# Folding stage of a decoder layer: split queries and values, their low parts around the last norm, and another dot-product instruction

**Trace summary.** How to read it: one execution, slowest core, us unless ns; L and a number is a source line. 1 busy time by engine, 2 the same in 40 slices (tenths; PEclk the granted TensorE clock), 3 DMA queues, 4 the chain that set the end, 5 groups by cost and what they waited for, 6 DMA issues and landing times. The chain is left out here.

```text
span 780.8 us, 12128 instructions
## 1 busy us (share of the span) xinstructions
PE 736.1 (94%) x4305; PEld 387.3 (50%) x4305; DVE 617.0 (79%) x1106; ACT 424.1 (54%) x883; POOL 152.8 (20%) x171
## 2 busy tenths in 40 slices
PE   7874898999999999999999999989899999999996
PEld 5442242333332333323232322248659999999986
DVE  4899799899989999999999970037746788888886
ACT  1454263677656667667676689952233333333354
POOL 2566000000000000000000000003224555565521
PEclk9997597899999999999999999999999999999999
DMA  7699341021000000000090000030002122222103
GB/s 215 176 250 277 62 123 28 15 69 28 28 1 2 1 2 2 1 1 1 6 309 2 1 2 1 1 118 2 0 1 69 64 78 84 84 84 84 42 1 108
DMA packets 27152, 47.32 MB, mean 61 GB/s; under 512 B 6112, under 2 KB 23008, under 8 KB 26336
## 3 DMA queue, kind: packets, MB, share of 16 engines
q1 hardware_dynamic: 25184, 43.94, 18.8%
q10 hardware_dynamic: 1920, 2.75, 1.2%
HBM read 38.16 MB, written 8.39 MB: 60 GB/s over the span
## 5 line engine op out<-in xcount | busy, mean ns | idle before, releaser
L640 ACT ACTIVATE probs<-psum 128x512 f32<-128x512 f32 (+3 forms) x640 | 289.1, 545 | 144.1 <-PE psum L751 143.5
L538 DVE TENSOR_REDUCE part_max<-psum 128x1 f32<-128x512 f32 (+3 forms) x560 | 338.4, 668 | 23.5 <-PE psum L728 16.8
L728 PE MATMUL psum<-k_stack,q_stack 96*128 96x512 bf16 (+4 forms) x640 | 197.1, 366 | 14.9 <-DVE psum L522 11.5
L751 PE MATMUL psum<-q_stack,k_stack 98*128 98x512 bf16 (+4 forms) x640 | 180.5, 355 | 1.6 <-DMA q_stack<-shift 1.4
L763 PE MATMUL psum<-probs,v_all 128*17 128x512 f32 (+3 forms) x1280 | 148.4, 536 | 0.0
L728 PEld LDWEIGHTS psum<-k_stack,q_stack 96*128 96x128 bf16 (+1 forms) x640 | 53.0, 99 | 181.0 <-DVE part_max L538 136.8
L751 PEld LDWEIGHTS psum<-q_stack,k_stack 98*128 98x128 bf16 (+1 forms) x640 | 60.4, 99 | 68.4 <-ACT probs L640 27.6
L931 POOL MEMSET eps<- 128x4 f32 x1 | 0.1, 103 | 441.3 <-POOLq L323 441.3
L1608 PE MATMUL psum<-ctx_part,qc_part 128*128 128x402 f32 x384 | 77.2, 350 | 1.8 <-PEq L916 1.8
L1698 PE MATMUL psum<-v_parts,p_part 128*128 128x512 f32 (+3 forms) x416 | 77.3, 342 | 0.0
L1608 PEld LDWEIGHTS psum<-ctx_part,qc_part 128*128 128x128 f32 x384 | 69.6, 189 | 3.3 <-issue 2.6
(11 more groups left out here) (165 smaller groups left out, 670.3 us busy)
## 6 DMA issues: line engine op xcount, KB each, us to landing
mask<-in_mask SPq DMA_DIRECT2D x16, 800.5 KB, 4.3
pieces<-k_stack SPq DMA_DIRECT2D x24, 256.0 KB, 5.0
q_stack<-pieces SPq DMA_DIRECT2D x24, 256.0 KB, 4.3
k_stack<-pieces SPq DMA_DIRECT2D x24, 256.0 KB, 4.7
x_sb<-in_x SPq DMA_DIRECT2D x4, 512.0 KB, 8.9
out<-x_sb SPq DMA_DIRECT2D x8, 256.0 KB, 2.8
q_stack<-in_ctxT SPq DMA_DIRECT2D x1, 1601.0 KB, 11.0
probs<-in_cos ACTq DMA_DIRECT2D x4, 256.0 KB
```

Source lines behind the costliest of these rows:

```text
L538: nc.vector.tensor_reduce(part_max[:, h:h + m, r, c:c + 1], src, axis=AX_X, op=ALU.max).then_inc(m_read, 1)
L640: nc.scalar.activation(probs[:, s % 2, h, col:BLK], s_bank[h][:, col:BLK], ACT.Exp, scale=ATTN_SCALE).then_inc(exp_done, 1)
L728: last = nc.tensor.matmul(out, q_stack[b][0:rows, g * G + h, r * P:(r + 1) * P], k_stack[c][0:rows, g * G + h, 0:keys], start=True, stop=True)
L751: nc.tensor.matmul(s_bank[h][:, col:BLK], k_stack[s // TPB][0:rows, g * G + h, (s % TPB) * P:(s % TPB + 1) * P], q_stack[b][0:rows, g * G ...
```

**Timings so far.**

- median of 3 runs: 781.27 us (779.21 to 783.09)
- profiled execution: 782.55 us, span 780.8 us
- granted TensorE clock, mean: 0.965 of full speed
- busy: PE, DVE, ACT, POOL: 94%, 79%, 54%, 20% of the span
- folding stage: about 519 to 584 us of the span

**Reference program.**

```python
x = x + self_attention(layernorm(x))                       # 2048 x 256, 16 heads
Q = q @ Wq.T + bq; K = k @ Wk.T + bk; V = v @ Wv.T + bv    # q = layernorm(x); k = v = ctx, 1601 x 256; width 1024
e = where(mask == 0, -2**15, einsum('bsd,btd->bst', Q, K) / sqrt(1024))
x = x + softmax(e) @ V @ Wo.T + bo
x = x + ffn(layernorm(x))                                  # ternary weight, clipped input
```

**Change tried.** Both operands of the query and the value products are now cut into a high and a low float32r part, and each product becomes three (high by high, high by low, low by high). ScalarE writes the high parts, as `cut` and `cut_weight` steps in its own order `ACT_ORDER`; VectorE subtracts to get the low parts. VectorE's loop ends one block earlier; then come the low parts of `w_qk` and of block 0, the last block's add and norm, the low parts of `w_vo` and of block 1, and, between the low parts of the values, those of blocks 2 and 3. The dot products are `scalar_tensor_tensor` with an accumulated output in place of `tensor_tensor_reduce`, and their constant is moved into `fill_base`.

```diff
-    w_vo, ones = keep["w_vo"], keep["ones"]
+    w_vo, w_vo_parts, ones = keep["w_vo"], keep["w_vo_parts"], keep["ones"]
+    fill_base = sb("fill_base", [P, 1])
+    w_qk_parts = [sb(f"w_qk{n}", [P, EC, E], F32R) for n in range(2)]
+    x2_parts = [sb(f"x2_part{n}", [P, 2, EC, BLK], F32R) for n in range(2)]
...
@@ -912,6 +920,13 @@
              ("output", 3), ("norm", 2), ("job", 5), ("query", 0), ("sum", 0), ("value", 0),
              ("norm", 3), ("value", 1), ("query", 1), ("value", 2), ("query", 2), ("value", 3), ("query", 3)]
     in_n = [step for step in ORDER if step[0] in ("norm", "query")]
+    cut_behind = {("job", 3): ("cut_weight", 0), ("norm", 1): ("cut", 0), ("norm", 2): ("cut", 1),
+                  ("job", 5): ("cut_weight", 1), ("query", 0): ("cut", 2), ("query", 1): ("cut", 3)}
+    ACT_ORDER = []
+    for step in ORDER:
+        ACT_ORDER.append(step)
+        if step in cut_behind:
+            ACT_ORDER.append(cut_behind[step])
 
     with nc.Block() as block:
 
@@ -985,12 +1000,12 @@
                 for k in range(TPB):
                     dve.wait_ge(xn_ready, tb * TPB + k + 1)
                     dve.wait_ge(dot_done, tb * TPB + k)
-                    nc.vector.tensor_tensor_reduce(out=dump[:, :], in0=xn[:, k, :], in1=row_w[:, 0:E], scale=1.0,
-                                                   scalar=row_w[:, E:E + 1], op0=ALU.mult, op1=ALU.add,
+                    nc.vector.scalar_tensor_tensor(out=dump[:, :], in0=xn[:, k, :], scalar=1.0, in1=row_w[:, 0:E],
+                                                   op0=ALU.mult, op1=ALU.mult,
                                                    accum_out=dots[:, k:k + 1]).then_inc(dot_done, 1)
 
                 dve.wait_ge(dot_done, tb * TPB + TPB)
-                nc.vector.tensor_scalar(row_fill[:, bass.ds(tb * TPB, TPB)], dots[:, :], -1.0, X_FILL,
+                nc.vector.tensor_scalar(row_fill[:, bass.ds(tb * TPB, TPB)], dots[:, :], -1.0, fill_base[:, :],
                                         ALU.mult, ALU.add).then_inc(fill_done, 1)
 
 
@@ -1009,10 +1024,33 @@
             dve.wait_ge(b_o_loaded, 16)
             nc.vector.tensor_tensor(row_b[:, :], w_bank[0][:, 0:E], b_o[:, :], ALU.add).then_inc(row_done, 1)
             dve.wait_ge(row_done, 1)
+            nc.vector.tensor_scalar(fill_base[:, :], row_w[:, E:E + 1], -1.0, X_FILL,
+                                    ALU.mult, ALU.add).then_inc(base_done, 1)
+            dve.wait_ge(base_done, 1)
             norm(0)
-            with dve.Fori(1, NB) as tb:
+            with dve.Fori(1, NB - 1) as tb:
                 add(tb)
                 norm(tb)
+
+            def lower_weight(n):
+                whole, (high, low) = ((w_qk, w_qk_parts), (w_vo, w_vo_parts))[n]
+                dve.wait_ge(w_high, n + 1)
+                nc.vector.tensor_tensor(low[:, :, :], whole[:, :, :], high[:, :, :].bitcast(F32),
+                                        ALU.subtract).then_inc(w_low, 1)
+
+            def lower_norm(tb):
+                dve.wait_ge(x2_high, tb + 1)
+                if tb >= 2:
+                    dve.wait_ge(n_ready, in_n.index(("query", tb - 2)) * EC + EC)
+                nc.vector.tensor_tensor(x2_parts[1][:, tb % 2, :, :], x2_t[:, :, tb, :],
+                                        x2_parts[0][:, tb % 2, :, :].bitcast(F32), ALU.subtract).then_inc(x2_low, 1)
+
+            lower_weight(0)
+            lower_norm(0)
+            add(NB - 1)
+            norm(NB - 1)
+            lower_weight(1)
+            lower_norm(1)
 
             dve.wait_ge(abs_everywhere, 1)
             nc.vector.tensor_scalar(keep["beta"][:, :], sum_at, 1.0 / (E * E), None, ALU.mult).then_inc(limit_done, 1)
@@ -1027,6 +1065,8 @@
             nc.vector.tensor_tensor(keep["minus_w"][:, :, :], ffn_w[:, :, :], above[:, :, :],
                                     ALU.subtract).then_inc(tern_step, 1)
             for n in range(V_EARLY):
+                if n in (1, 2):
+                    lower_norm(n + 1)
                 j = V_JOBS[n][0]
                 dve.wait_ge(v_high, n + 1)
                 nc.vector.tensor_tensor(v_parts[:, j:j + 2, 1, :], v_bank[n].rearrange("p (m e) -> p m e", m=2),
@@ -1070,6 +1110,17 @@
                         nc.scalar.activation(qc_parts[0][:, h, :, :], x2_t[:, :, 0, h * P:(h + 1) * P],
                                              ACT.Copy).then_inc(qc_high, 1)
 
+            def cut_weight(n):
+                act.wait_ge(w_copied, 2 * n + 2)
+                whole, (high, _) = ((w_qk, w_qk_parts), (w_vo, w_vo_parts))[n]
+                nc.scalar.activation(high[:, :, :], whole[:, :, :], ACT.Copy).then_inc(w_high, 1)
+
+            def cut_norm(tb):
+                act.wait_ge(n_copied, in_n.index(("norm", tb)) * EC + EC)
+                if tb >= 2:
+                    act.wait_ge(n_ready, in_n.index(("query", tb - 2)) * EC + EC)
+                nc.scalar.activation(x2_parts[0][:, tb % 2, :, :], x2_t[:, :, tb, :], ACT.Copy).then_inc(x2_high, 1)
+
             def value(n):
                 j = V_JOBS[n][0]
                 act.wait_ge(v_ready, n + 1)
@@ -1078,10 +1129,11 @@
 
             for c in range(EC):
                 nc.scalar.activation(ctx_parts[0][:, c, 0:S2], ctx_t[:, c, :], ACT.Copy).then_inc(ctx_high, 1)
-            steps = {"turn": turn_attn, "norm": turn_norm, "query": query, "value": value,
+            steps = {"turn": turn_attn, "norm": turn_norm, "query": query, "value": value, "cut": cut_norm,
+                     "cut_weight": cut_weight,
                      "job": take,
                      "output": lambda tb: None, "sum": lambda n: None}
-            for what, n in ORDER:
+            for what, n in ACT_ORDER:
                 steps[what](n)
 
         @block.tensor
@@ -1157,11 +1209,14 @@
             def query(tb):
 
                 pe.wait_ge(n_copied, in_n.index(("query", tb)) * EC)
-                pe.wait_ge(w_copied, 2)
+                pe.wait_ge(w_low, 1)
+                pe.wait_ge(x2_low, tb + 1)
                 for c in range(EC):
                     for k in range(EC):
-                        last = nc.tensor.matmul(n_bank[c], w_qk[:, k, c * P:(c + 1) * P], x2_t[:, k, tb, :],
-                                                start=k == 0, stop=k == EC - 1)
+                        for w, r in ((0, 0), (0, 1), (1, 0)):
+                            last = nc.tensor.matmul(n_bank[c], w_qk_parts[w][:, k, c * P:(c + 1) * P],
+                                                    x2_parts[r][:, tb % 2, k, :],
+                                                    start=k == w == r == 0, stop=k == w == 1)
                     last.then_inc(n_ready, 1)
 
             def total(_):
@@ -1172,13 +1227,16 @@
                 nc.tensor.matmul(sum_at, ones[:, :], abs_sum[:, :], start=True, stop=True).then_inc(abs_everywhere, 1)
 
             def value(n):
-                pe.wait_ge(w_copied, 4)
+                pe.wait_ge(w_low, 2)
+                pe.wait_ge(ctx_low, EC)
                 pe.wait_ge(a_copied, NB * EC)
                 pe.wait_ge(x_added, NB * 2)
                 for m, j in enumerate(V_JOBS[n]):
                     for k in range(EC):
-                        last = nc.tensor.matmul(v_bank[n][:, m * E:(m + 1) * E], ctx_t[:, k, j * P:(j + 1) * P],
-                                                keep["w_vo"][:, k, :], start=k == 0, stop=k == EC - 1)
+                        for r, w in ((0, 0), (0, 1), (1, 0)):
+                            last = nc.tensor.matmul(v_bank[n][:, m * E:(m + 1) * E],
+                                                    ctx_parts[r][:, k, j * P:(j + 1) * P], w_vo_parts[w][:, k, :],
+                                                    start=k == w == r == 0, stop=k == r == 1)
                 last.then_inc(v_ready, 1)
 
             steps = {"turn": turn, "output": output, "norm": normed, "query": query, "job": job, "sum": total,
@@ -1704,9 +1762,11 @@
             for n in range(V_EARLY, len(V_JOBS)):
                 for m, j in enumerate(V_JOBS[n]):
                     for k in range(EC):
-                        last = nc.tensor.matmul(v_bank[n][0:keys_of(j), m * E:(m + 1) * E],
-                                                ctx_t[:, k, j * P:j * P + keys_of(j)], w_vo[:, k, :],
-                                                start=k == 0, stop=k == EC - 1)
+                        for r, w in ((0, 0), (0, 1), (1, 0)):
+                            last = nc.tensor.matmul(v_bank[n][0:keys_of(j), m * E:(m + 1) * E],
+                                                    ctx_parts[r][:, k, j * P:j * P + keys_of(j)],
+                                                    w_vo_parts[w][:, k, :],
+                                                    start=k == w == r == 0, stop=k == r == 1)
                 last.then_inc(v_ready, 1)
             pairs(pe, body)
 
```

More of the change, by code:

```diff
@@ L896, in fold @@
     row_done = sem("row_done")
+    base_done = sem("base_done")
+    w_high = sem("w_high")
```

(6 more changed lines are left out.)

**Effect.** Slower: a run takes 1.1% more time than it did.

The changed kernel takes 789.41 us in the median of 4 runs (788.11 to 791.10), the kernel before 780.84 us in its 4. The ratio is 1.0108, with a 95% interval of 1.0081 to 1.0136, that is 6.3 to 10.6 us. The profiled executions stand 5.8 us apart (788.32 against 782.55 us).

A forecast was written before the change was run, and what follows sets the result against it. VectorE paces the folding stage, whose end moves the kernel's end: the value weight's low part at 573.8 us plus 15.1 us of TensorE work gives 588.9 against 582.75, 6.1 us later; forecast 787.2 us, range 784.2 to 789.6.

The forecast's parts named there:

- The wait: End of folding stage: first value product waits for the value weight's low part, done at 573.8; TensorE idle some 9 us.
- The pace of the stage: Folding stage: VectorE sets the pace, norm by norm; a later stage end moves the kernel's end.
- The dot products: Each norm: one of four stands behind GpSimd's bias addition, 2.34 us; the three-operand instruction is expected to stand as long.
- The last norm's end: VectorE: low parts of first weight and block, 0.7 and 1.3 us, move it from 571.06 to 573.1 us.
- The tail: TensorE after the wait: four value jobs 5.6, transposes 1.1, three query blocks 8.4, together 15.1 us, ending at 588.9.
- a value job of twelve is 1.4 us: Value products on TensorE: twelve 256-column passes at 0.117 us each make one job of 1.4 us.
- The strongest way to no loss: Folding norms: only the special instruction stands; each norm loses 1.9 us of standing, kernel 781.8 us; within 0.5%: chance 0.16.

**Why the prediction was right, and which terms were off.**

The main cause of the measured loss: the first value product on TensorE waits for the low part of the value weight, and VectorE writes that part only behind the last norm with its four dot products. TensorE stood 8.35 us there, and its stretch from the second block's transposes to the first score grew from 56.84 to 63.69 us. With that one subtraction moved ahead of the last block's add, the kernel took 785.27 us, against 789.41 for the change and 781.24 for the kernel before beside it; with the other low parts moved ahead as well it took 780.39 us, a ratio to before of 0.9991 (0.9962 to 1.0020).

- **The wait.** The prediction had TensorE idle for some 9 us ahead of the first value product; it was 8.35 us. It had the later end of the stage move the end of the kernel; from the first score on the kernel took 196.3 us before and 196.0 after. It forecast 787.2 us, and the kernel took 789.41, 0.2 us below the top of the range (784.2 to 789.6); the stage was forecast 6.1 us longer and its stretch grew by 6.85 in the profiled pair.
- **A wait that was not named.** The first query block, ahead of the value product, stood 1.68 us for the low part of block 0. It cost nothing on top here, because the value product behind it had to wait for VectorE in any case.
- **The pace of the stage.** The prediction had VectorE set it, norm by norm. Before, TensorE stood for VectorE's last two norms, 2.2 us together, and 0.6 us for an add, and it was busy for 52.2 of the stretch's 56.8 us. With shorter dot products alone it stood 2.0 us for these norms, and its stretch was not shorter (57.05 us); so VectorE held TensorE up by little, and that step holds in part only.
- **The dot products.** Forecast: the three-operand instruction, with two SBUF inputs, stands behind GpSimd's bias addition as long as the special one. It did, 2.42 us against 2.34, and put alone into the kernel before it left the time as it was (ratio 0.9998, 0.9970 to 1.0026). SBUF — State Buffer, a page of the Trainium skill, says under "Who interferes with whom" that a VectorE instruction with two SBUF inputs contends with a GpSimd instruction that reads SBUF, and under "Summary: rules for kernel authors" that the second one to issue fully blocks until the first finishes. The trace agrees that the second one stands: the dot product that started 0.19 us after GpSimd's addition (566.81 against 566.62) ended at 569.23, 0.27 us after GpSimd's 568.96. These 0.27 us are less than the 0.42 us of a dot product alone, so not all of its time came behind the addition.
- **The last norm's end: forecast too late.** The low parts ahead of the last norm were priced at 0.7 + 1.3 = 2.0 us, so that the last norm's VectorE work would end that much later. Counted from the second block's transposes on, it ended at 44.45 us against 43.39 before, 1.06 us later. The two subtractions hold up what follows by 0.61 and 1.13 us, less than their durations of 0.69 and 1.22, as each overlaps the next instruction; the loop that gave way there had 0.35 us of issue ahead of its add; and the last three norms, with the shorter dot products, took 0.37 us less together.
- **The tail: forecast too short.** Four value jobs, the transposes and three query blocks were priced at 15.1 us and took 16.85 us, from 571.88 to 588.73. The term that was off most is "a value job of twelve is 1.4 us", taken from products that ran at a granted clock of 1.00. The first job came after the 8.35 us without a product, at a granted clock of 0.50, the lower of the two levels (1.2 of 2.4 GHz), and took 2.73 us (571.88 to 574.61); the other three took 1.52 each. Query blocks took 2.76 to 3.03 where 2.8 stood. TensorE: Matmul & The Clock Gate, a page of the Trainium skill, says in "Part 1: The HAM clock gate" that the clock is at half its rate when the array has been idle; the 0.50 agrees.
- **Errors that offset each other.** About 0.9 us too late in one term, 1.75 too short in the other: the sum missed the stage by 0.75 us only because the two partly cancelled, which is luck. The forecast time was 2.2 us too low; what is left of that beside the stage's 0.75 is not located by these runs.

Granted clock of the changed kernel in the first value job, the second, and the second query block (us, busy us and count by engine, PEclk):

```profile
571.90:574.60 2.70, 2.70 (x12) 2.70 (x13) 2.60 (x7) 0.00 (x0) 0.00 (x0) 0.50 0.00 0
575.50:577.00 1.50, 1.50 (x15) 1.50 (x14) 1.50 (x3) 0.94 (x2) 0.00 (x0) 1.00 0.00 0
577.00:579.70 2.70, 2.70 (x14) 2.23 (x13) 1.00 (x2) 0.60 (x1) 0.00 (x0) 1.00 0.02 6
```

So some 1.2 of the 6.85 us are the slow first job (2.73 against 1.52 us), a price of the wait on top of the wait.

The strongest way to no loss that was named, that the standing belonged to the special dot-product instruction alone and each norm would end 1.9 us sooner, did not happen, as the 2.42 us show. The time also varies ahead of the stage: the stretch began at 527.67 us in the profiled execution of the kernel before, at 526.79 in that of the changed one, and at 522.84 in that of the kernel before with the new dot products alone. So the difference of the medians, 8.6 us, and the stretch's 6.85 are not expected to meet exactly; the interval of 6.3 to 10.6 us holds the latter.

Why the split itself gained nothing is seen in the kernel with all low parts early: a query block falls from 3.4 to about 2.9 us and a value job from 1.72 to 1.5, but the add of the last block comes later on VectorE, and TensorE stands 2.0 us for the last norm's rows (1.1 before) and 1.7 us for the low part of block 0. There too the time lost was more than the waits: the value job behind that wait of 2.0 us and the last norm's transposes ran at a granted clock of 0.50 and took 2.70 us, where the other three took about 1.5 (timeline of TensorE, and the clock of that job):

```profile
568.25 1.20 PE L1205 MATMUL psum<-ident,xn 128*128 128x128 f32 x8 [1.97 <-DVE xn L997]
569.10 2.91 PE L1237 MATMUL psum<-w_vo,ctx_part 128*128 128x256 f32 x12
571.80 3.27 PE L1217 MATMUL psum<-x_part,w_qk 128*128 128x512 f32 x12
...
569.10:571.80 2.70, 2.70 (x15) 2.70 (x14) 2.60 (x4) 0.98 (x2) 2.70 (x1) 0.50 0.00 0
```

Without these 1.2 us its stretch, 0.79 us over before, would by this estimate have come out some 0.4 us under it. Not every wait is followed by a slow job: with the low part of the value weight alone moved ahead, TensorE stood 1.98 us at the same place, and the value job behind ran at a granted clock of 1.00.

**What to carry to other kernels.**

An operand that is cut into parts gets a new producer, and that producer's place in its engine's queue decides the time: put each part ahead of the long work that its consumer doesn't need, and read which instruction the consumer's wait names. After one such wait is taken away, look at the next in the same queue before counting the gain. A wait of TensorE can cost more than its length: behind the 8.35 us here twelve products took 2.73 us at half clock in place of 1.52.

**What the runs showed of the hardware.**

- In these runs the start order decided who stood. With the 1024-column subtraction of block 1 put straight behind the last norm's rows, VectorE was first by 0.34 us, and GpSimd's bias addition took 3.46 us where it took 2.34 in the changed kernel. The first dot product behind the subtraction took its usual 0.42 us; the second, which started while the addition was still under way, stood and took 2.41 us. The two timelines of that kernel:

```profile
568.10 1.23 DVE L1046 TENSOR_TENSOR x_part<-x_t,x_part 128x1024 fp32r<-128x1024 f32 x1
569.24 0.42 DVE L1004 SCALAR_TENSOR_TENSOR dump<-xn,row_w 128x256 f32<-128x256 f32 x1
...
569.77 2.41 DVE L1004 SCALAR_TENSOR_TENSOR dump<-xn,row_w 128x256 f32<-128x256 f32 x1
```

```profile
568.44 3.46 POOL L964 TENSOR_TENSOR x_sb<-x_sb,row_b 128x1024 f32 x1 [1.67 <-DVE xn L997]
```

- Twelve float32r products of 256 columns took 1.52 us at a granted clock of 1.00, 0.127 us each, where the products of the feed-forward part of the kernel before, at the same clock, stepped by 0.117; why they differ was not tried.
